# Moving the own-row multiply of an attention stage from VectorE to GpSimd in a graph network

**Profile.** The page is one execution under the profiler, slowest core; times in us unless marked ns, Lnnn a source line. Parts: engine busy times, 40 slices in busy tenths (PEclk is TensorE's granted clock), DMA queues, the critical chain, the costliest instruction groups (busy, mean ns, idle before and its releaser), DMA issues. The chain is left out here.

```text
span 9418.7 us, 77459 instructions
## 1 busy us (share of the span) xinstructions
PE 5714.1 (61%) x19953; PEld 3086.7 (33%) x19953; DVE 5329.6 (57%) x14589; ACT 3226.9 (34%) x5537; POOL 6459.5 (69%) x6274
## 2 busy tenths in 40 slices
PE   6656565665669865464646200598997976610397
PEld 5623232332335422232322100243334644300264
DVE  4235454545546566666656588544458975510596
ACT  0034343444423333343424101243445753300153
POOL 7777777777777577777777777775770017767477
PEclk7578787878779977777778655799998988855698
DMA  6764332332369733232323222222334532222353
GB/s 164 125 142 121 99 105 86 102 103 90 103 169 262 225 92 102 85 102 86 99 90 99 80 76 81 66 72 71 80 76 137 188 127 75 74 47 52 91 177 119
DMA packets 1086302, 1021.92 MB, mean 108 GB/s; under 512 B 653551, under 2 KB 709245, under 8 KB 1073313
## 3 DMA queue, kind: packets, MB, share of 16 engines
q1 hardware_dynamic: 847422, 884.62, 30.4%
q0 software_dynamic: 200480, 130.29, 7.9%
q10 hardware_dynamic: 37955, 2.05, 0.5%
HBM read 494.44 MB, written 599.31 MB: 116 GB/s over the span
## 5 line engine op out<-in xcount | busy, mean ns | idle before, releaser
L812 POOL DMA_INDIRECT gathered<-u,place_of_source x1564 | 1638.8, 1048 | 513.0 <-issue 475.3
L812 POOL DMA_INDIRECT gathered<-hop,place_of_source x1564 | 1603.4, 1025 | 508.6 <-issue 475.4
L847 DVE TENSOR_TENSOR weighted<-gathered,bank 128x512 f32<-128x512 f32 (+1 forms) x490 | 335.7, 685 | 1401.2 <-DMA gathered<-hop,place_of_source 670.5
L861 DVE SCALAR_TENSOR_TENSOR sums<-sums,same_as_before,weighted 128x64 f32<-128x64 f32 x3510 | 986.8, 281 | 96.3 <-DVE weighted L847 41.0
L812 POOL DMA_INDIRECT gathered<-x,row_of_source x782 | 806.1, 1031 | 295.1 <-issue 232.4
L874 DVE SCALAR_TENSOR_TENSOR first_node_sum<-sums,ends_first,first_node_sum 128x64 f32<-128x64 f32 x2786 | 781.6, 281 | 7.1 <-DVE sums L861 5.9
L531 PE MATMUL bank<-dense_tmp,mean 128*128 128x512 f32 x980 | 526.6, 653 | 80.4 <-ACT dense_tmp L540 79.1
L2700 POOL DMA_INDIRECT out_dram<-lane_out,node_to_write x392 | 396.1, 1011 | 215.5 <-issue 116.1
L812 POOL DMA_INDIRECT gathered<-y,place_of_source x391 | 410.5, 1050 | 190.9 <-issue 118.8
L835 PE MATMUL bank<-sums,goes_on_into 128*128 128x64 f32 x22 | 7.6, 448 | 858.1 <-DVE sums L861 858.1
L812 POOL DMA_INDIRECT pair<-h_sage,row_of_source x391 | 405.6, 1037 | 171.6 <-issue 117.3
(11 more groups left out here) (533 smaller groups left out, 14393.7 us busy)
## 6 DMA issues: line engine op xcount, KB each, us to landing
head_sums<-head_sums SPq DMA_DIRECT2D x98, 1024.0 KB, 4.7
y<-conv_out SPq DMA_DIRECT2D x294, 256.0 KB
conv_out<-y SPq DMA_DIRECT2D x245, 256.0 KB, 3.2
hop<-sums SPq DMA_DIRECT2D x196, 256.0 KB, 2.1
turned<-rows_turned SPq DMA_DIRECT2D x196, 256.0 KB, 2.7
cat<-turned SPq DMA_DIRECT2D x196, 256.0 KB
u<-conv_out SPq DMA_DIRECT2D x196, 256.0 KB, 2.0
lane_raw<-x SPq DMA_DIRECT2D x196, 256.0 KB, 3.5
```

Source lines behind the costliest of these rows:

```text
L812: return e.indirect_dma_start(out=into, out_offset=None, in_=tab, in_offset=bass.IndirectOffsetOnAxis(ap=index, axis=0), bounds_check=top, ...
L847: e.tensor_tensor(weighted[g % 2][:, 0:n, :], st.rows_of(g), over(st.weight[:, cols], D), ALU.mult).then_inc(st.weighed.handle, 1)
L861: e.scalar_tensor_tensor(s[:, k, :], b, go[:, t:t + 1], m[:, k, :], ALU.mult, ALU.add).then_inc(st.summed.handle, 1)
```

**Old kernel.**

- device time, median of 3: 9420.52 us
- profiled execution: 9420.45 us
- its span: 9418.7 us
- TensorE busy: 5714.1 us (61%)
- VectorE busy: 5329.6 us (57%)
- ScalarE busy: 3226.9 us (34%)
- GpSimd busy: 6459.5 us (69%)
- mean DMA rate: 108 GB/s

**Computes.**

```python
xl = (h @ Wg_l + bg_l).reshape(n, heads, d)      # 4 heads of 64
xr = (h @ Wg_r + bg_r).reshape(n, heads, d)
z = leaky_relu(xl[s2] + xr[d2], 0.2)             # s2, d2: edges and each node to itself
logit = einsum('ehd,hd->eh', z, att)
a = exp(logit - segment_max(logit, d2)[d2])
alpha = a / segment_sum(a, d2)[d2]
out = segment_sum(alpha[:, :, None] * xl[s2], d2).mean(axis=1) + b_gat
mu, var = out.mean(-1), out.var(-1)
out = elu((out - mu) * rsqrt(var + 1e-5) * gamma + beta)
x = _layernorm(x + out)
```

**Patch.** In the first attention layer VectorE no longer multiplies a group's own rows with their shares. GpSimd does it, group after group, with the same operands, the same wait for the loaded rows, and the same wait for the buffer of `heads`; it signals `owned` as VectorE did. GpSimd's gather of the first sum, issued before ahead of the last four turns of its loop, now follows the loop. The second attention layer, where `v2` is false, is as it was. The diff has no other part.

```diff
--- before.py
+++ after.py
@@ -2689,10 +2689,15 @@
                             e.wait_ge(*kept[i](16 * n))
                         gather(e, srows, headrow[:, 0:1], head[:, :], RP - 1).then_inc(found_head.handle, 16)
                     for g in range(NG):
+                        if v2:
+                            e.wait_ge(*mine_in[g % LANES](16 * (g // LANES + 1)))
+                            if g >= 5:
+                                e.wait_ge(*turned_in(g - 5))
+                            e.tensor_tensor(heads_of(O[g % 5][:]), each_head(mine[g % LANES], K8), per_head(shares(g)[:, HEADS:, :], K8),
+                                            ALU.mult).then_inc(owned.handle, 1)
+                            continue
                         if g == NG - 4:
                             first_heads()
-                        if v2:
-                            continue
                         W, l, j = lanes[g % LANES], g % LANES, g // LANES
                         e.wait_ge(*W.at(j, 0, STEPS))
                         for k in range(K8):
@@ -2701,7 +2706,9 @@
                                 out=out, out_offset=bass.IndirectOffsetOnAxis(ap=scat[:, t:t + 1], axis=0),
                                 in_=W.out[0][0][:, k * D:(k + 1) * D], in_offset=None, bounds_check=last_node,
                                 oob_is_err=False).then_inc(put[l].handle, 16)
-                    if not v2:
+                    if v2:
+                        first_heads()
+                    else:
                         for l, n in enumerate(in_slots(LANES, lambda g: 1)):
                             e.wait_ge(*put[l](16 * K8 * n))
 
@@ -2743,11 +2750,12 @@
                             if k == 3:
                                 steps.to(due(g, 0.4))
                         steps.to(due(g, 0.6))
-                        if g >= 5:
-                            e.wait_ge(*turned_in(g - 5))
-                        e.wait_ge(*(mine_in[l](16 * (g // LANES + 1)) if v2 else lanes[l].loaded[0](16 * (g // LANES + 1))))
-                        e.tensor_tensor(heads_of(o[:]), each_head(mine[l], K8), per_head(shares(g)[:, HEADS:, :], K8),
-                                        ALU.mult).then_inc(owned.handle, 1)
+                        if not v2:
+                            if g >= 5:
+                                e.wait_ge(*turned_in(g - 5))
+                            e.wait_ge(*lanes[l].loaded[0](16 * (g // LANES + 1)))
+                            e.tensor_tensor(heads_of(o[:]), each_head(mine[l], K8), per_head(shares(g)[:, HEADS:, :], K8),
+                                            ALU.mult).then_inc(owned.handle, 1)
                         steps.to(due(g, 0.8))
                         if g == NG - 1:
                             e.wait_ge(*carried(1))
```

**Forecast.** VectorE and TensorE were both taken to fill the stage; 8.5 us of VectorE work plus 4.5 us of hold-up made 13.0 us per group, 1.95 us more, 95 us over 49 groups: 9515 us, range 9402 to 9585 us.

**After the run.** Change in run time: +0.68%.

The changed kernel takes 9489.52 us, the median of 8 runs (9482.73 to 9495.74), against 9426.64 us for the kernel before, the median of its 8 runs (9414.73 to 9437.94). The medians differ by 62.9 us. The ratio is 1.0068, with a 95% interval from 1.0057 to 1.0079: slower by 0.7%, and clear of the noise.

What follows compares the result with a forecast made beforehand.

Steps and rivals of the forecast that it cites:

- mutual exclusion of the two engines at SBUF: First attention layer's last stage: VectorE with two SBUF inputs and a reading GpSimd instruction exclude each other; slower 0.69.
- a free move: Same stage: both engines run undisturbed, VectorE about 8.8 us per group, TensorE sets the pace, about 9404 us; faster 0.20.
- What bounds the stage: Last stage: TensorE's 388 of 400 us would stay, so the gain is at most some 16 us over 540 us.
- The hold-up itself: Each group: VectorE's two-operand instructions stand still while GpSimd's multiply runs, about 4.5 us.
- The size: GpSimd's multiply per group: two to three times a 1.8 us index fill of 2048 elements, about 4.5 us.
- A term that was put at nothing: VectorE's idle time per group: absent from the sum 8.5 + 4.5 = 13.0 us.
- The three terms that were listed for the 8.5 us: VectorE's remaining work per group: other multiply 2.28 us, eight running sums about 4.1 us, small steps about 2.9 us.

**Why the prediction was right, and which terms were off.**

The prediction was slower, by mutual exclusion of the two engines at SBUF; this was right, and it is the main cause of the outcome. The predicted 9515 us lies some 25 us above the measured 9489.52 us, and its range, 9402 to 9585 us, would also have held the outcome of a free move, so the range proves little; what shows the mechanism is the runs told here. The move takes one 2.28 us multiply per group off VectorE and puts a 3.69 us multiply on GpSimd, and for 3.41 us of it VectorE's running sums stand still: over the stage they grew from 188.8 to 355.8 us. When GpSimd's instruction only wrote the same tile, the sums were 188.8 us again and the kernel took 9420.43 us; when GpSimd did the multiply twice, the sums took 518.0 us and the kernel 9650.07 us.

- **What bounds the stage.** It was said that VectorE and TensorE both fill it, so a free offload could gain little, at most some 16 us. The bound held: with GpSimd only filling the tile and VectorE at 316.67 of 400 us, TensorE was busy 396.27 us, a group took 10.87 instead of 11.05 us, and the kernel's ratio to the one before was 0.9992 (0.9982 to 1.0002). The time that was named for a free move, about 9404 us, was too low: this run took 9420.43 us beside 9428.24 us of the kernel before, 7.8 us less and within the noise.
- **The hold-up itself.** It was assumed that VectorE's two-operand instructions stand still while GpSimd's multiply runs. The runs show it, with its conditions: it takes an operand that GpSimd reads from SBUF (a copy that reads one held the sums up by 1.59 us per group, a fill that reads none by nothing), and two SBUF operands on VectorE (with the sums replaced by reductions of one operand all 390 took 403 to 422 ns, the 23 that started inside a GpSimd multiply too, and a VectorE step with one operand in PSUM and one in SBUF ran beside the multiply undisturbed). Each GpSimd multiply held up one VectorE instruction, 49 of 49. By the Trainium skill, SBUF — State Buffer, Who interferes with whom, a VectorE instruction with two SBUF inputs contends with a GpSimd instruction that reads SBUF and not with one that only writes it. The trace agrees, with 3.41 us held up per group for the multiply and none for the fill.
- **The size.** This is the first term that was off: the GpSimd multiply was put at about 4.5 us, two to three times an index fill of this width that was put at 1.8 us. A fill of the tile did take 1.81 us, but the multiply only twice that, 3.69 us, and 3.41 us of it reached VectorE, since the sum that is held ends 0.28 us after the multiply, where by itself it takes 0.48 us. By the Trainium skill, GPSIMD Engine Reference, Performance versus the Vector engine, an add of 2048 f32 elements takes 4497 ns; this multiply took 3685 ns, and the measurement decides here.
- **A term that was put at nothing.** This is the second. The sum was 8.5 us of VectorE's other work and 4.5 us of hold-up, 13.0 us per group and 95 us in all, as if VectorE had no idle time. A group takes 12.36 us: 8.51 us of other work, 3.48 us of hold-up (49 in 48 groups) and 0.37 us in which VectorE is idle, as it was for 0.33 us per group before. The two misses partly cancel. With the hold-up at its measured size and nothing else changed the sum would have been 11.9 us per group and a loss of some 41 us, and 63 us were measured; that the forecast came as near from the other side is in part luck. The three terms that were listed for the 8.5 us, 2.28, 4.1 and 2.9 us, add up to 9.3 us. They are lengths of records, which overlap; as busy time 8.5 us was right.
- **The account.** VectorE's old multiply held it for 2.21 us (the next instruction started that much after it, at 7406.03 and 7408.24 us), 106 us for the 48 between the start of the first group and that of the last. The sums lost 167.0 us there, so 61 us are lost net. VectorE's idle time between the same two starts grew by 1.8 us (530.19 - 514.27 = 15.9 us before, 593.36 - 575.61 = 17.8 us after). Together that is 63 us, which is what the group time, 12.36 against 11.05 us, and the medians, 62.9 us, say. These are the old multiply and its follower before, and the busy times between the two starts, before and after (length, then TensorE, its weight loads, VectorE, ScalarE, GpSimd):

```profile
7406.03 2.29 DVE L2749 TENSOR_TENSOR heads<-own_rows,logits 128x2048 f32<-128x2048 f32 x1
7408.24 0.75 DVE L592 SCALAR_TENSOR_TENSOR lane_a<-lane_a,v_gamma,lane_tmp 128x512 f32<-128x512 f32 x1
...
7136.34:7666.53 530.19, 505.26 (x2506) 318.12 (x2507) 514.27 (x661) 381.47 (x642) 0.00 (x0) 0.99 0.59 189
```

```profile
7145.95:7739.31 593.36, 523.88 (x2504) 319.12 (x2505) 575.61 (x612) 377.39 (x642) 185.50 (x49) 0.98 0.53 169
```

- **What was not the cause.** GpSimd's long wait for its own rows, 268.9 of 400 us, looks like the bottleneck in the changed kernel and is not: it was 302.3 us in the variant that only fills and lost nothing, and in the changed kernel TensorE waited for GpSimd's product once in the whole stage, for 9.9 us. The granted clock was 1.00 in the middle of the stage in both kernels. The later gather of the first sum, issued behind GpSimd's loop, waits for the last store of the sums in either kernel; after the change it still was released by that store.

**What to carry to other kernels.**

Before moving work from VectorE to GpSimd, compare the time that it frees with the time for which it will stop VectorE: for f32 operands in SBUF here 2.21 us were freed and 3.41 us lost per group. The hold-up was absent where GpSimd's instruction read no SBUF (the fill) and where VectorE's instruction beside it had at most one SBUF operand (the reductions). It is not enough that most of VectorE's work is of that kind: what counts is the instruction that meets GpSimd's. And look at the other engines first: with TensorE 97% busy beside a VectorE that is 97% busy, even a move without any hold-up gained 0.18 us in 11.05.

**What had not been expected.**

- GpSimd is held up too. In the run with one-operand reductions in place of the sums a multiply that started during VectorE's two-operand multiply (7416.95 to 7419.23 us) took 5.43 us instead of 3.69 us, and five in a row took 23.50 us instead of 18.4:

```profile
7417.34 5.43 POOL L2696 TENSOR_TENSOR heads<-own_rows,logits 128x2048 f32<-128x2048 f32 x1 [13.28 <-DMA own_rows<-h_sage]
```

- Where the hold-up falls can decide its price. With cheaper, undisturbed work in the place of the sums the kernel took 9668.01 us in its one run, 178 us more than the changed kernel. GpSimd's multiply then mostly met the small steps that TensorE waits for, 80.4 of 400 us behind one of them, and TensorE's granted clock was 0.84 there instead of 1.00. Idle time of TensorE makes up 91 us of the 178, and longer records of the same matmuls 87 us.
- On GpSimd a tile of 128x2048 f32 took 1.81 us to fill, 1.90 us to copy and 3.69 us to multiply. The first read was nearly free. The multiply, with its second operand, took twice as long as the copy; whether by the read or by the arithmetic was not tried.
